# Moving a small row product and half of a weight preparation to an earlier place in a fused attention and feed-forward block

## The edit

The row product is placed on TensorE after the last query product and ahead of the Gram products, and it uses bank 4 and not bank 3. ScalarE makes `row_parts` ahead of the last query sigmoids. VectorE makes the second half of the ternary down weights right after the first, ahead of the statistics of the last query products.

```diff
@@ bank_uses
     use(("qkv", Q, 1, second), 6)
     use(("valueT", 1, image), 5)
     use(("qkv", Q, 1, image), 7)
+    use(("ffn_rows",), 4)
     for c in range(DIM_CHUNKS):
         for half in range(2):
             use(("gram", c, half), ((1, 5), (2, 3))[c][half])
...
     proj(image, 1, 7)
-    use(("ffn_rows",), 3)
     up(first, 0)
@@ tensor
             value_transpose(1, image)
             qkv(Q, 1, image)
+            bank = claim(("ffn_rows",))
+            pe.wait_ge(row_weight_ready, 1)
+            pe.wait_ge(down_ready, 2)
+            matmuls(bank[0:4, 0:DIM], [(row_weights[:, c, :], down_sign[:, DIM * c:DIM * (c + 1)])
+                                       for c in range(HIDDEN_CHUNKS)]).then_inc(bank_full[BANK[("ffn_rows",)]], 1)
             for c in range(DIM_CHUNKS):
                 gram_product(c)
...
             proj_group(2, (1,))
-
-            bank = claim(("ffn_rows",))
-            pe.wait_ge(row_weight_ready, 1)
-            pe.wait_ge(down_ready, 2)
-            matmuls(bank[0:4, 0:DIM], [(row_weights[:, c, :], down_sign[:, DIM * c:DIM * (c + 1)])
-                                       for c in range(HIDDEN_CHUNKS)]).then_inc(bank_full[BANK[("ffn_rows",)]], 1)
 
             pe.wait_ge(up_ready, 2)
             up_tile(0, 0)
@@ scalar
             sigmoids(Q, 0)
             values(1, image)
+            bank = full(("ffn_rows",))
+            for r in range(2):
+                act.activation(row_parts[:, r, :], bank[0:4, 0:DIM], ACT.Copy, scale=row_sign[r])\
+                    .then_inc(row_parts_ready, 1)
             sigmoids(Q, 1)
...
                 xT_hi("x2T", x2T_hi, k, first)
-            bank = full(("ffn_rows",))
-            for r in range(2):
-                act.activation(row_parts[:, r, :], bank[0:4, 0:DIM], ACT.Copy, scale=row_sign[r])\
-                    .then_inc(row_parts_ready, 1)
             gelu(0, 0)
@@ vector
             ternary_down(0)
+            ternary_down(1)
             qkv_statistics(Q, 1, first)
             qkv_statistics(Q, 1, second)
             qkv_statistics(Q, 1, image)
...
             att_lo(0, 0, first)
-            ternary_down(1)
             att_lo(1, 1, first)
```

## The program it belongs to

```python
def _branch(x, W, gamma, beta):            # q, k and v
    h = einsum('bnd,ed->bne', x, W)
    hn = (h - mean(h, tokens)) * rsqrt(var(h, tokens) + BN_EPS) * gamma + beta
    return sigmoid(4.0 * (hn - V_TH))

q, k, v = _branch(x, Wq, ...), _branch(x, Wk, ...), _branch(x, Wv, ...)
vv  = einsum('bhnd,bhne->bhde', v_h, v_h)            # the Gram products
out = einsum('bhnd,bhde->bhne', heads(q * k) * scale, vv)
attention = einsum('bnd,ed->bne', out, Wp) + bp

def absmean(W):                                       # ternary weights
    Ws = W / (mean(abs(W)) + EPS)
    return sign(Ws) * minimum(round(abs(Ws)), 1.0)

h = gelu(einsum('btd,hd->bth', x, absmean(W_fc)))
h = layernorm(h, ln_w, ln_b)
ffn = einsum('bth,dh->btd', h, absmean(W_proj))

h = h + attention(layernorm(h))
h = h + ffn(layernorm(h))
```

## Baseline

| | |
|---|---|
| median time | 135.15 us |
| runs | 134.89, 135.15, 135.30 us |
| profiled execution, own time | 135.17 us |
| span of the profiled execution | 133.4 us |
| granted TensorE clock | 1.00 |
| busy TensorE (matmul) | 128.6 us, 96% |
| busy VectorE | 106.7 us, 80% |
| busy ScalarE | 66.9 us, 50% |
| busy GpSimd | 48.5 us, 36% |
| chain that ended last | PE 71%, DVE 12%, DMA 6%, ACT 2%, POOL 2%, issue 2% |

### Its profile

How to read it: one execution, slowest core, us unless ns; L and a number is a source line. 1 busy time by engine, 2 the same in 40 slices (tenths; PEclk the granted TensorE clock), 3 DMA queues, 4 the chain that set the end, 5 groups by cost and what they waited for, 6 DMA issues and landing times.

```text
span 133.4 us, 2251 instructions
## 1 busy us (share of the span) xinstructions
PE 128.6 (96%) x838; PEld 114.0 (85%) x838; DVE 106.7 (80%) x252; ACT 66.9 (50%) x98; POOL 48.5 (36%) x65
## 2 busy tenths in 40 slices
PE   6999999999999989999999999999999999999991
PEld 6877888887888869999997688888798999999991
DVE  0059988898979789894999989999889869995721
ACT  3000486996996636750132475888666445650000
POOL 1006030029210142994303099049894981020000
DMA  4999990000000000000000000000001101112122
GB/s 153 285 394 397 422 375 28 0 2 0 0 0 0 2 5 0 0 0 5 0 0 0 0 2 0 5 0 0 0 7 39 39 0 39 44 39 79 45 77 79
DMA packets 4299, 8.55 MB, mean 64 GB/s; under 512 B 576, under 2 KB 2624, under 8 KB 4032
## 3 DMA queue, kind: packets, MB, share of 16 engines
q1 hardware_dynamic: 4288, 8.41, 17.2%
HBM read 6.83 MB, written 1.57 MB: 63 GB/s over the span
## 4 chain that ended last, share of the span: by engine, by line
PE 71%; DVE 12%; DMA 6%; ACT 2%; POOL 2%; issue 2%; SPq 2%; POOLq 0%; DVEq 0%
PE psum L417 24%; PE psum L516 8%; PE psum L517 8%; PE psum L423 8%; DMA embed<-embed_in 6%; PE psum L487 5%; DVE bn_stats L917 5%; PE psum L545 4%; PE psum L433 4%; PE psum L448 3%; PE psum L464 3%; POOL bn_rstd L810 2%; DVE up_sign L933 2%; PE psum L468 2%; ACT act_qkv L688 2%
## 5 line engine op out<-in xcount | busy, mean ns | idle before, releaser
L417 PE MATMUL psum<-down_sign,gT_hi 128*128 128x256 f32 x96 | 23.6, 286 | 0.0
L417 PE MATMUL psum<-down_sign,gT_lo 128*128 128x256 f32 x96 | 23.3, 283 | 0.0
L516 PE MATMUL psum<-up_sign,x2T_hi 128*128 128x512 f32 x48 | 19.6, 408 | 0.0
L718 ACT ACTIVATE gT_hi<-psum,columns 128x512 fp32r<-128x512 f32 x24 | 15.1, 688 | 8.1 <-PE psum L423 8.1
L517 PE MATMUL psum<-up_sign,x2T_low 128*128 128x512 f32 x48 | 18.8, 392 | 0.0
L417 PEld LDWEIGHTS psum<-down_sign,gT_lo 128*128 128x128 f32 x96 | 18.4, 191 | 0.1
L417 PEld LDWEIGHTS psum<-down_sign,gT_hi 128*128 128x128 f32 x96 | 18.3, 191 | 0.1
L1005 DVE SCALAR_TENSOR_TENSOR gT_lo<-psum,columns,gT_hi 128x512 fp32r<-128x512 f32 x24 | 16.8, 742 | 1.9 <-ACT gT_hi L718 1.9
L713 ACT ACTIVATE g<-psum 128x1024 f32<-128x1024 f32 x12 | 12.3, 1027 | 10.0 <-PE psum L517 8.7
L805 POOL TENSOR_TENSOR norm_rstd<-norm_var,minus_half 128x4 f32<-128x4 f32 x6 | 6.3, 1051 | 28.3 <-DVE norm_var L892 28.3
L688 ACT ACTIVATE act_qkv<-psum,bn_shift,bn_slope 128x512 f32<-128x512 f32 x18 | 12.7, 787 | 5.0 <-DVE bn_shift L951 5.0
(11 more groups left out here) (91 smaller groups left out, 259.1 us busy)
## 6 DMA issues: line engine op xcount, KB each, us to landing
embed<-embed_in SPq DMA_DIRECT2D x6, 384.0 KB, 7.5
out<-h SPq DMA_DIRECT2D x12, 128.0 KB, 1.7
h<-text_in SPq DMA_DIRECT2D x2, 512.0 KB, 7.0
w_up<-w_up_in SPq DMA_DIRECT2D x1, 1024.0 KB, 10.0
w_down<-w_down_in SPq DMA_DIRECT2D x1, 1024.0 KB, 12.0
w_qkv<-w_qkv_in SPq DMA_DIRECT2D x1, 512.0 KB, 8.8
w_qkv<-w_qkv_in SPq DMA_DIRECT2D x1, 256.0 KB, 8.1
w_proj<-w_proj_in SPq DMA_DIRECT2D x1, 256.0 KB, 12.1
```

What stands on the lines that cost most here:

```text
L417: last = pe.matmul(dst, stationary, moving, start=(i == 0), stop=(i == len(pairs) - 1))
L516: pe.matmul(bank, x2T_hi[:, k, at], w, start=(k == 0), stop=False)
L718: act.activation(gT_hi[s % 2][:, c, :], full(("gT", c, order[s])), ACT.Copy, scale=ln_w[:, c:c + 1])\
```

## On the chip

Change in run time: +0.52%.

| | before | after |
|---|---|---|
| median time | 135.01 us (20 runs, 134.32 to 135.46) | 135.66 us (20 runs, 135.12 to 135.97) |
| ratio to before | 1 | 1.0052, 95% interval 1.0037 to 1.0067 |
| span of the profiled execution | 133.4 us | 133.4 us |
| busy TensorE (matmul) | 128.6 us | 128.7 us |
| granted TensorE clock | 1.00 | 1.00 |

The change makes the kernel 0.5% slower, about 0.7 us (0.50 to 0.90 by the interval; 0.65 between the medians). The two profiled executions have the same span all the same: the one of after reached the place of the change 0.6 us sooner, because the image loads came sooner. In the list of TensorE's waits the kernel before has a wait for them, and the kernel after has none. The columns are: who waited for whom, us in total, times, longest.

The account below looks back on a forecast made before the run. TensorE was taken to set the pace where the change acts, with one hand-over to VectorE: 135.15 + 0.6 lost at the Gram products - 0 for the removed product = 135.7 us, range 135.1 to 136.2.

Parts of the forecast that it names:

- The removed product fills a wait: Ahead of the up products, at 70.65 us: the 0.92 us taken off TensorE becomes idle time, priced at 0.
- The delay runs on unshortened: From the mixes and projection through residual, norm and low parts to TensorE's end: all move by the same 0.6 us.
- The Gram products, forecast 0.57 to 0.6 us late: After the last query product: row product waits for the second ternary half until about 47.4, so Gram products start about 48.35.
- VectorE's move, priced at 0 and at most 0.3 us: Query statistics move back 1.2 us, but VectorE has slack against the Gram products and sheds 1.2 us later: 0, at most 0.3.

## Review

### Why the prediction was right, and which of its prices was wrong

Main cause. The change makes TensorE reach the projection 0.64 us late (15.17 against 14.53 us, counted from the start of the first half of the ternary down weights), and the 0.9 us of TensorE that it takes away further on buys nothing. The delay has two causes side by side. VectorE's move is enough for all of it: alone, it made the last matmul 0.64 us late and the kernel took 1.0043 times before (1.0021 to 1.0065). The row product's move gives over half of it: alone, in a kernel that makes the product from the first ternary half only, the last matmul came 0.36 us late in the trace (the time was 1.0052 times before, 1.0026 to 1.0077). With both it came 0.62 us late. The delays do not add up, because TensorE waits for the later of the two.

- **The time.** Forecast 135.7 us, by 0.6 us lost and nothing gained; measured 135.66 us, 1.0052 times before (1.0037 to 1.0067).
- **The removed product fills a wait.** This step held, with one row read too broadly. VectorE makes the low parts of the up product's input x2T, two for each group of tiles. The prediction said that the up products already waited 0.19 us for them; before, the first up product started without a wait, and only its third weight load waited 0.19 us, for the second low part. After, TensorE is idle ahead of the first up product for 0.63 us, ended by the first low part, and the third weight load waits 0.24 us for the second. With the old product cut to an eighth of its columns, the wait was 0.42 us and the stretch to the last matmul 85.69 us against 85.72 us. From the projection to the last matmul seven kernels took 71.16 to 71.24 us, with the old product whole, cut or gone. So TensorE and the chain of VectorE were level at that point, and the price of the removed 0.92 us was rightly 0.
- **The delay runs on unshortened.** From the projection on this held: +0.63 us at the second residual add, +0.63 at the low parts, +0.62 at TensorE's last matmul. From the start of the projection to the last matmul it is 71.19 us before and 71.17 us after.
- **The Gram products, forecast 0.57 to 0.6 us late.** They were 0.72 us late, and 0.40 us with the row product's move alone, so 0.32 us of it is the wait for the second ternary half. That half ended 2.47 us after the start of the first, as forecast, but TensorE started the product only at 2.62 us, 0.14 us after VectorE's end in the chain; the sum had left this hand-over out. The image values, which the Gram products used to wait for, were ready at 47.09 us, before the product was over at 47.91. Between the start of the Gram products and the mixes 0.08 us of the 0.72 came back (6.12 us before, 6.04 after), which brought the delay near the forecast again.
- **VectorE's move, priced at 0 and at most 0.3 us.** This step was wrong. The prediction said that VectorE had slack against the Gram products and that it sheds the 1.2 us later. The slack was 0.52 us, the wait of the first scaling of the second Gram product in the trace before, and TensorE's second mix left it an estimated 0.14 us more: that scaling starts at 54.00 us, takes 0.61 us of the chain and needs 0.14 us to be seen by TensorE, so 54.75 us, and the mix starts at about 54.89 us (53.97 and 8 of 48 matmuls in 5.52 us). Then 1.20 - 0.52 - 0.14 = 0.54 us stay, and the run with VectorE's move alone lost 0.59 us up to the projection. With VectorE's move alone, TensorE's second mix waited 0.37 us for that scaling. What is shed later, the old place of the ternary half at 56.97 us, lies behind that wait and gave back nothing: VectorE was waiting for the projection there, 1.04 us ahead of its first residual add before, and 1.96 us after.
- **So the sum was right with one of its two causes left out.** In the whole change the row product's delay hid VectorE's: the second mix has no wait for the scaling, which was ready some 0.14 us ahead of it (an estimate: 54.05 + 0.61 + 0.14 = 54.80 us against 54.02 and 8 of 48 matmuls in 5.52 us, 54.94). That the time came out right is in part luck. With the product cut to one chunk at the new place, the Gram products were on time and the last matmul still 0.60 us late, where the prediction's reckoning gives no loss: making the early product cheaper would not have saved the change. In the whole change the row product itself is late because it waits 0.37 us for VectorE's second ternary half, so VectorE's move has a part in that path as well.

### What to carry to other kernels

Work taken from an engine just ahead of a wait buys only what is left once that wait is counted: look for the idle time of the engine, or of its weight load, at the instruction behind it. When work moves earlier on an engine that runs in program order, set its duration against the smallest wait between its new place and its old one, on that engine and then on the engine that it feeds; slack behind that point gives nothing back. Where a change moves work on two engines, try each move alone: delays side by side do not add up, and one can hide the other.

### What the runs showed of the hardware

A product of 128x1 by 128x1 on VectorE can take nearly eight times as long beside GpSimd. In the timeline of the kernel before, `bn_slope` takes 0.16 us for one set of channels, and 1.22 us for the last one, which starts 0.06 us after a GpSimd product and ends with it (50.76 and 50.75 us):

```profile
44.56 0.16 DVE L946 TENSOR_TENSOR bn_slope<-bn_rstd,bn_gain 128x1 f32<-128x1 f32 x1 [0.66 <-POOL bn_rstd L810]
...
49.54 1.22 DVE L946 TENSOR_TENSOR bn_slope<-bn_rstd,bn_gain 128x1 f32<-128x1 f32 x1 [0.44 <-POOL bn_rstd L810]
...
49.48 1.27 POOL L861 TENSOR_TENSOR act_qkv<-act_qkv 128x512 f32<-128x512 f32 x1
```

The Trainium skill, "SBUF — State Buffer", section "SBUF: two separate sides", says that a VectorE instruction with two SBUF inputs and a GpSimd instruction that reads SBUF need the same port pair, that the one that starts first holds it for its whole instruction, and that the other is blocked. This trace agrees: the short product has two SBUF inputs, and it ends with the long one. In all seven traces it takes 1.21 or 1.22 us. Before, VectorE still waited 0.52 us further on, so this 1.1 us was off the chain that ended last; with VectorE's move alone, the same 1.22 us stands in the chain that ended last. That it could be taken out there was not tried.
